# Attention phase of a small transformer tower: TensorE's thin matmuls placed between its dense ones, a second buffer for the transposed input, and a new order of stages on VectorE and ScalarE

## The chip, the cores and the metric

The kernel runs on one core of one Trainium2 chip. The metric is the device time of one execution in microseconds (us); the median of several executions stands for a kernel. TensorE multiplies matrices, VectorE and ScalarE work elementwise, GpSimd does a few tiny operations, and SyncE (SP in the profile) issues the DMA transfers, one after another in its own program order.

## The reference

Of the whole tower (token embedding, attention, a feed-forward layer with adapters, a second attention-like read and a quantized feed-forward layer) only the first attention layer matters here. It works on 32 images (batches) of 128 tokens and a class token, each row 1024 wide, with 8 heads of 16:

```python
h = h + _L0_attn_ref(_layernorm(h, axis=-1), Wqk_w, Wqk_b, Wv_w, Wv_b, Wo_w, Wo_b)

qk = (x @ Wqk_w.T + Wqk_b).reshape(b, n, H, E, 2)      # q and k interleaved
v = (x @ Wv_w.T + Wv_b).reshape(b, n, H, E)
scores = jnp.einsum('bhqd,bhkd->bhqk', q, k)
attn = jax.nn.softmax(scores, axis=-1) / jnp.asarray(HEAD_DIM ** 0.5, x.dtype)
out = jnp.einsum('bhsl,bhlv->bhsv', attn, v)
return out @ Wo_w.T + Wo_b
```

The phase also normalizes the result for the next layer and takes its mean over the tokens.

## The kernel before

`attend_phase` takes one batch (128 tokens on the 128 partitions, 1024 columns) at a time. The work of a batch is cut into stages, each a small function on one engine, and each engine runs its stages in a fixed list, written out by hand in its call of `pipeline`: a list of (stage, offset). In step i an engine goes once through its list and runs each stage for batch i + offset. Steps below 8 and from 28 on are written out, steps 8 to 27 are a loop of two steps. Semaphores join the engines; an engine that waits runs nothing behind the wait.

What a batch goes through, with its stage names: SP loads the embedded batch into `x0` (`load`, L728, two buffers); VectorE takes its mean and variance (`norm_a`, through the helper `stats`, L680 to L686); GpSimd takes the power; ScalarE normalizes (`norm_x`) and rounds to fp16 (`high`); VectorE takes the rest (`x_low`, L1116); SP transposes both parts by DMA (`turn_h`, `turn_l`, L740 and L745) into one buffer `xT`. TensorE projects q, k and v (`column`, L774 and L779). VectorE keeps v (`keep`, L1098 and L1101), ScalarE scales q and k (`keys`), TensorE makes the scores in two parts (`score0`, `score1`, L810), VectorE takes the top of each row (`softmax`, L1135 to L1144), ScalarE the exponentials (`exps`). TensorE transposes them (`turn_p`, L802) and multiplies by the values (`values`, L827); VectorE normalizes (`norm_o`, L1121 to L1130); TensorE turns the result (`turn_o`, L845), ScalarE and VectorE split it (`o_out`, `o_low`, L1111), TensorE projects it out (`out_project`, L854 to L857). VectorE adds this to a second copy of the input, `x0r`, that SP loads again (`residual`, L1089; `reload`, L734, two buffers). The sum `x1` is stored, normalized once more (`stats_1`, again through `stats`; `norm_1`; `high_1`; `low_1`, L1107), stored as an fp16 pair (`store_pair`, L753), and its mean over the tokens is taken by 16 thin matmuls, one column each (`mean_x`, L838 and L839; `mean_out`, L1153). Beside this, a quantizer of later weights runs on VectorE (`quantum`: L1072 to L1077 in even steps, L1080 in odd ones), ScalarE (`integers`) and SP (`quant_in`, L718, and `quant_out`, L724, each in every second step). In steps 0 to 7 SP also loads later weights (`ffn_in`, 1 MB a step).

The order on SP decides when a transfer is issued, and this list is not touched by the change:

```python
pipeline(sp, [(store_pair, -5), (load, 3), (turn_h, 1), (turn_l, 1), (store, -3), (reload, 0),
              (ffn_in, 0), (bias_rows, 0), (quant_out, -1), (quant_in, 1)], 8, 28)
```

`reload` of step i begins with `after(sp, s["x1"], b - 1)`: it may overwrite its `x0r` buffer only when `residual` has read the batch before last, and that `residual` is the one of VectorE's own step i. Behind `reload` in SP's order stand the quantizer's transfers and, in the next step, `store_pair` and `load`. The `norm_a` that reads this load is that of VectorE's step i + 1.

Of the kernel before, what the change touches and what calls it, by code (L numbers as in the profile page):

```python
# [23 lines left out]
F16 = mybir.dt.float16  # L24
# [6 lines left out]
KT = D // P  # L31
HEADS, HD = 8, 16
# [48 lines left out]
def capped(count):  # L81

    return min(count, B) if isinstance(count, int) else count
# [508 lines left out]
def attend_phase(nc, w, ident, carried, dram):  # L592

    with ExitStack() as ctx:
# [22 lines left out]
        st, mv, tick = sb("st", [P, 2, 6]), sb("mv", [P, 2]), sb("tick", [P, 1])  # L617
# [5 lines left out]
        xT = sb("xT", [P, KT, P])  # L623
        pair16 = xT[:].rearrange("p a b -> p (a b)").bitcast(F16).rearrange("p (k a b) -> p k a b", k=2, a=KT)
        eo, kus, kb = sb("eo", [P, 2]), sb("kus", [P, 2]), sb("kb", [P, 2])
# [3 lines left out]
        wop = sb("wop", [P, 2, D], F16)  # L629
# [9 lines left out]
        with ExitStack() as sub:  # L639
# [15 lines left out]
            xh, xlow = xp[:, 0:D], xp[:, D:2 * D]  # L655
            xTh, xTl = pair16[:, 0], pair16[:, 1]
            free = w["wqkv"][:].rearrange("p j t k -> p (j t k)")
# [30 lines left out]
            with nc.Block() as block:  # L688
                @block.sync
                def _(sp):  # L690
# [45 lines left out]
                    def turn_h(b, turn, k):  # L736
                        sp.wait_ge(s["ones16"], 1)
                        sp.wait_ge(s["xh"], b + 1)
                        sp.wait_ge(s["qkv"], b + 1)
                        sp.dma_start_transpose(xTh, xh).then_inc(s["xTh"], 16)  # L740

                    def turn_l(b, turn, k):
                        sp.wait_ge(s["ones16"], 1)
                        sp.wait_ge(s["xlow"], b + 1)
                        sp.dma_start_transpose(xTl, xlow).then_inc(s["xTl"], 16)  # L745

# [20 lines left out]
                def _(pe):  # L767
                    def column(b, j):
                        out = qkv[:, j, :] if j < 2 else vnew
                        for kt in range(KT):  # L770
                            for part in range(2):
                                l, r = ((wpair[:, part, j, kt, :], xTh[:, kt, :]) if j < 2 else
                                        (xTh[:, kt, :], wvp[:, part, kt, :]))
                                pe.matmul(out, l, r, start=(kt == 0 and part == 0), stop=False)  # L774
                        if j == 0:
                            pe.wait_ge(s["xTl"], 16 * (b + 1))
                        for kt in range(KT):
                            l, r = ((wpair[:, 0, j, kt, :], xTl[:, kt, :]) if j < 2 else (xTl[:, kt, :], wvp[:, 0, kt, :]))
                            last = pe.matmul(out, l, r, start=False, stop=(kt == KT - 1))  # L779
                        return last  # L780

                    def project_q(b, turn, k):
                        pe.wait_ge(s["xTh"], 16 * (b + 1))
                        if isinstance(b, int) and b == 0:
                            pe.wait_ge(s["wlow"], 1)
                        after(pe, s["qk"], b)
                        after(pe, s["mean"], b - 4)
                        column(b, 0)

                    def project_kv(b, turn, k):  # L790
                        column(b, 1)
                        after(pe, s["kv"], b)
                        after(pe, s["o2"], b - 1)
                        if isinstance(b, int) and b == 0:
                            pe.wait_ge(s["wlow"], 2)
                        column(b, 2).then_inc(s["qkv"], 1)

# [24 lines left out]

                    def values(b, turn, k):
                        pe.wait_ge(s["pT"], b + 1)
                        pe.wait_ge(s["kv"], capped(b + 2))
                        for h in range(HEADS):
                            last = pe.matmul(small[:, h * (HD + 1):(h + 1) * (HD + 1)], pT[:, h, :],  # L827
                                             vall[:, bass.ds(b, 1), :, h].rearrange("p a e -> p (a e)"),
                                             start=True, stop=True)
                        last.then_inc(s["pv"], 1)  # L830

# [14 lines left out]

                    def out_project(b, turn, k):
                        pe.wait_ge(s["aoTl"], b + 1)
                        if isinstance(b, int) and b == 0:
                            pe.wait_ge(s["wlow"], 3)  # L850
                            pe.wait_ge(s["bo3"], 48)
                        for half in range(2):
                            cols = slice(half * 512, half * 512 + 512)
                            pe.matmul(y[:, cols], aoTh[:], wop[:, 0, cols], start=True, stop=False)  # L854
                            pe.matmul(y[:, cols], aoTh[:], wop[:, 1, cols], start=False, stop=False)
                            pe.matmul(y[:, cols], aoTl[:], wop[:, 0, cols], start=False, stop=False)
                            last = pe.matmul(y[:, cols], ones3[:], bo3[:, cols], start=False, stop=True)  # L857
                        last.then_inc(s["y"], 1)
                    cT = w["class_xT"]
# [11 lines left out]
                    for c, flat in enumerate((w["flat_q"], w["flat_k"])):  # L871
                        for kt in range(KT):
                            last = pe.matmul(prologue["U"].rearrange("p (t c h) -> p t c h", t=KT, c=2)[:, kt, c, :],
                                             flat[:, kt * P:(kt + 1) * P], both[:, c, :], start=True, stop=True)
                    last.then_inc(s["U"], 1)
                    pipeline(pe, [(project_q, 0), (turn_o, -2), (project_kv, 0), (turn_p, -1), (out_project, -2), (score0, 0),
                                  (mean_x, -4), (score1, 0), (values, -1)], 8, 28)

                @block.scalar
                def _(act):  # L880
# [30 lines left out]
                    def keys(b, turn, k):  # L911
                        act.wait_ge(s["qkv"], b + 2)
                        after(act, s["s1"], b)
# [18 lines left out]
                    def sizes(b, turn, k):  # L932

                        if isinstance(b, int) and b >= B - KT:
                            if b == B - KT:
                                act.wait_ge(s["ffn"], 16 * (KT + KT + RT))
                            for t in range(2 * (b - B + KT), 2 * (b - B + KT) + 2):
# [5 lines left out]
                    act.wait_ge(s["consts"], 1)  # L943
                    pipeline(act, [(high_1, -4), (exps, -1), (o_out, -2), (keys, 0), (norm_x, 2), (p_out, -1), (norm_1, -3),
                                   (high, 2), (integers, 0), (sizes, -5)], 8, 28)
# [40 lines left out]
                def _(dve):  # L986
                    dve.memset(ones16[:], 1.0).then_inc(s["ones16"], 1)
                    dve.memset(tick[:], 0.0).then_inc(s["qkv"], 1)
                    go = Chain(dve, s["dve"])
# [106 lines left out]
                    def keep(b, turn, k):  # L1096
                        dve.wait_ge(s["qkv"], b + 2)
                        dve.scalar_tensor_tensor(cs[:, :, bass.ds(b, 1), :].rearrange("p c a h -> p c (a h)"),  # L1098
# [52 lines left out]
                    def mean_out(b, turn, k):  # L1151
                        dve.wait_ge(s["meant"], b + 1)
                        dve.tensor_scalar(mean[:, :, bass.ds(b, 1)], means.unsqueeze(2), 1.0 / X_SCALE, None, ALU.mult)\  # L1153
                           .then_inc(s["mean"], 1)
                    pipeline(dve, [(stats_1, -3), (o_low, -2), (low_1, -4), (keep, 0), (norm_a, 3), (prepare, 3), (quantum, 0),
                                   (residual, -2), (mean_out, -4), (softmax, 0), (norm_o, -1), (x_low, 2)], 8, 28)

# [984 lines left out]
```

## Time and profile before

| | |
|---|---|
| median of 3 runs (lowest to highest) | 1918.04 us (1918.02 to 1925.49) |
| the profiled execution | 1921.32 us, its span 1919.6 us |
| granted TensorE clock over the span | 0.898 of full |
| TensorE, VectorE, ScalarE busy, share of the span | 89%, 76%, 42% |
| the attention loop's stretch, 402.94 to 642.42 us (18 rounds) | 13.3 us a round |

A round is one step of the pipeline, from a batch's q projection to the next batch's. Work of an engine is counted from its instructions, so an engine that waits is not busy; the granted clock is the share of TensorE's full 2.4 GHz that the chip granted, averaged over a stretch in which it stands at either 1.2 or 2.4 GHz.

### The profile page before, as it was taken

How to read it: one execution, taken by the hardware profiler on the slowest of the kernel's cores; microseconds unless marked ns; L12 is line 12 of the kernel's file. 1: busy time of each engine (PE TensorE's matmuls, PEld its weight loads, DVE VectorE, ACT ScalarE, POOL GpSimd, SP SyncE). 2: the span in 40 equal slices, each digit the busy share in tenths (PEclk: the TensorE clock that was granted, in tenths of full speed). 3: DMA queues.
4: the chain of work that ended last, by engine and by line, in shares of the span. 5: the costliest groups of instructions: out<-in, count | busy, mean ns of one | idle time of the engine just before them, and what ended most of it. 6: DMA issues, size and time to landing. Idle time of an engine off the chain costs nothing. (4 is left out here: it accounts for less than half of the span.)

```text
span 1919.6 us, 36414 instructions
## 1 busy us (share of the span) xinstructions
PE 1700.9 (89%) x13835; PEld 1138.1 (59%) x13835; DVE 1451.4 (76%) x3102; ACT 813.3 (42%) x1339; POOL 165.2 (9%) x286
## 2 busy tenths in 40 slices
PE   2577988899999958899999999999999999999852
PEld 1466877687888846555556565655555555555411
DVE  7999766788888846267878787878787878787754
ACT  6699455577666753022323232323222222222210
POOL 1000011122212110000000000000000000000000
PEclk7798887789878865999999999999999999999966
DMA  1255489878777835332524242423333333333210
GB/s 47 64 144 123 127 224 234 232 232 230 229 213 227 228 119 110 88 77 62 105 62 100 66 94 70 88 76 85 80 81 84 76 88 73 91 73 94 48 41 14
DMA packets 353724, 220.58 MB, mean 115 GB/s; under 512 B 299872, under 2 KB 321648, under 8 KB 353648
## 3 DMA queue, kind: packets, MB, share of 16 engines
q1 hardware_dynamic: 353344, 219.42, 45.2%
q8 instruction: 49, 0.80, 0.2%
q10 hardware_dynamic: 304, 0.13, 0.1%
q14 instruction: 27, 0.22, 0.0%
HBM read 76.56 MB, written 71.64 MB: 77 GB/s over the span
## 5 line engine op out<-in xcount | busy, mean ns | idle before, releaser
L1773 ACT ACTIVATE tw_q<-tw_yb 128x1024 bf16<-128x1024 f32 x32 | 33.8, 1057 | 430.4 <-DVE tw_yb L1514 430.4
L1622 PE MATMUL tw_h<-w_quant,tw_qT 128*128 128x512 bf16 x512 | 119.1, 387 | 12.5 <-DMA tw_qT<-tw_q 6.8
L1690 PE MATMUL tw_h<-w_quant,tw_q2T 128*128 128x512 bf16 x512 | 120.4, 390 | 10.3 <-DMA tw_q2T<-tw_q 10.3
L774 PE MATMUL at_qkv<-at_xT,at_wpair 128*128 128x128 f16 x1024 | 101.6, 278 | 23.7 <-DVE at_mean L1153 23.0
L1785 POOL TENSOR_TENSOR tw_s<-tw_v,tw_mhalf 128x1 f32<-128x1 f32 x32 | 48.6, 1519 | 758.1 <-DVE tw_v L1525 758.1
L774 PEld LDWEIGHTS at_qkv<-at_xT,at_wpair 128*128 128x128 f16 x1024 | 95.6, 133 | 26.2 <-issue 21.5
L256 PE MATMUL tok_out<-w_ffn,tok_g 128*128 128x256 f32 x192 | 63.7, 416 | 41.4 <-DVE w_ffn L404 28.0
L1745 ACT ACTIVATE tw_hb<-tw_hb 128x1024 f32<-128x1024 f32 x32 | 33.8, 1057 | 156.5 <-DVE tw_hb L1875 156.5
L1611 PE MATMUL tw_y<-w_ffn,tw_xT 128*128 128x512 f16 x256 | 97.3, 380 | 0.0
L1612 PE MATMUL tw_y<-w_ffn,tw_xT 128*128 128x512 f16 x256 | 97.3, 380 | 0.0
L1678 PE MATMUL tw_y<-w_ffn,tw_uTh 128*128 128x512 f16 x256 | 97.2, 380 | 0.0
L1613 PE MATMUL tw_y<-w_ffn,tw_xT 128*128 128x512 f16 x256 | 97.0, 379 | 0.0
L1611 PE MATMUL tw_y<-w_ffn 128*128 128x512 f16 x256 | 97.0, 379 | 0.0
L1612 PE MATMUL tw_y<-w_ffn 128*128 128x512 f16 x256 | 97.0, 379 | 0.0
L1613 PE MATMUL tw_y<-w_ffn 128*128 128x512 f16 x256 | 97.0, 379 | 0.0
L1680 PE MATMUL tw_y<-w_ffn,tw_uTl 128*128 128x512 f16 x256 | 97.0, 379 | 0.0
L1679 PE MATMUL tw_y<-w_ffn,tw_uTh 128*128 128x512 f16 x256 | 97.0, 379 | 0.0
L1622 PEld LDWEIGHTS tw_h<-w_quant,tw_qT 128*128 128x128 bf16 x512 | 50.5, 99 | 76.4 <-DMA tw_qT<-tw_q 14.7
L1690 PEld LDWEIGHTS tw_h<-w_quant,tw_q2T 128*128 128x128 bf16 x512 | 51.1, 100 | 74.3 <-DMA tw_q2T<-tw_q 10.8
L1919 DVE TENSOR_SCALAR tw_sums<-tw_rrs 1x1 f32 (+1 forms) x32 | 4.5, 142 | 117.9 <-PE tw_ubank L1660 117.9
L1599 PE MATMUL tw_ubank<-w_ffn 128*128 128x128 f16 x512 | 87.9, 221 | 5.5 <-DMA w_ffn<-xp_scratch 3.5
L1600 PE MATMUL tw_ubank<-w_ffn 128*128 128x128 f16 x512 | 87.9, 221 | 0.0
(570 smaller groups left out, 5010.1 us busy)
## 6 DMA issues: line engine op xcount, KB each, us to landing
w_quant<-x_scratch SPq DMA_DIRECT2D x64, 512.0 KB, 4.1
x_scratch<-tok_st SPq DMA_DIRECT2D x64, 256.0 KB, 4.3
x_scratch<-w_quant SPq DMA_DIRECT2D x32, 512.0 KB, 2.9
xp_scratch<-w_quant SPq DMA_DIRECT2D x32, 512.0 KB, 4.3
tw_x<-x_scratch SPq DMA_DIRECT2D x32, 512.0 KB, 4.5
out<-tw_ob SPq DMA_DIRECT2D x32, 512.0 KB, 5.1
w_ffn<-in_L_ffn_w SPq DMA_DIRECT2D x32, 256.0 KB, 4.2
w_ffn<-in_L_ffn_W_org SPq DMA_DIRECT2D x8, 512.0 KB, 5.2
```

The costliest lines, as they stand in the source:

```text
L256: pe.matmul(out[i % 2][:, j, :], g1[i % 4][:, j].rearrange("p a b -> p (a b)"), ee[i % 4][:, j, :], start=True, stop=False)
L774: pe.matmul(out, l, r, start=(kt == 0 and part == 0), stop=False)
L1599: pe.matmul(ubank[:, j, :], hi, xT[odd][:, kt, :], start=(kt == 0), stop=False)
L1600: pe.matmul(ubank[:, j, :], hi, xT[odd][:, KT + kt, :], start=False, stop=False)
L1611: pe.matmul(y[:, cols], xT[odd][:, kt, :], hi, start=(kt == 0), stop=False)
L1612: pe.matmul(y[:, cols], xT[odd][:, kt, :], lo, start=False, stop=False)
L1613: pe.matmul(y[:, cols], xT[odd][:, KT + kt, :], hi, start=False, stop=False)
L1622: last = pe.matmul(h[:, cols], qT[:, kt, :], w["w1"][:, kt, cols], start=(kt == 0), stop=(kt == KT - 1))
L1678: pe.matmul(y[:, cols], uTh[:, j, :], hi, start=False, stop=False)
L1679: pe.matmul(y[:, cols], uTh[:, j, :], lo, start=False, stop=False)
L1680: last = pe.matmul(y[:, cols], uTl[:, j, :], hi, start=False, stop=(j == RT - 1))
L1690: last = pe.matmul(h[:, cols], q2T[:, kt, :], w["w3"][:, kt, cols], start=(kt == 0), stop=(kt == KT - 1))
```

## The change

It has five parts, all in `attend_phase`.

- The transposed input gets two buffers, in `c_room`, in turn. The start value of the semaphore `qkv` goes from 1 to 2, so a transpose waits for the v projection of the batch before the last one, not of the last one.
- The k projection signals by itself (`qkr`), and ScalarE's `keys` waits for that instead of the v projection.
- `project_kv`, `values` and `out_project` are cut in two; the bias matmuls of the output projection come first (`out_bias`), each half of the projection is a stage.
- TensorE's list is written in a new order, in which short and thin matmuls alternate with the projections.
- VectorE's and ScalarE's lists are written in a new order. On VectorE `residual` goes from the eighth place to the last, `keep` from the fourth to behind `norm_a` and `quantum`, and `x_low` ahead of `norm_o`.

```diff
-            xTh, xTl = pair16[:, 0], pair16[:, 1]
+            xT16 = [w["room"][:, k, :].bitcast(F16).rearrange("p (k a b) -> p k a b", k=2, a=KT) for k in range(2)]
...
-                        sp.dma_start_transpose(xTh, xh).then_inc(s["xTh"], 16)
+                        sp.dma_start_transpose(xT16[k][:, 0], xh).then_inc(s["xTh"], 16)
...
-                    def project_kv(b, turn, k):
-                        column(b, 1)
+                    def project_k(b, turn, k):
+                        column(b, 1, k).then_inc(s["qkr"], 1)
+
+                    def project_v(b, turn, k):
                         after(pe, s["kv"], b)
...
+                    def values_a(b, turn, k):
+                        pe.wait_ge(s["pT"], b + 1)
+                        pe.wait_ge(s["kv"], capped(b + 2))
+                        values(b, 0)
+
+                    def values_b(b, turn, k):
+                        values(b, 1).then_inc(s["pv"], 1)
...
-                    def out_project(b, turn, k):
+                    def out_bias(b, turn, k):
                         pe.wait_ge(s["aoTl"], b + 1)
...
-                    pipeline(pe, [(project_q, 0), (turn_o, -2), (project_kv, 0), (turn_p, -1), (out_project, -2), (score0, 0),
-                                  (mean_x, -4), (score1, 0), (values, -1)], 8, 28)
+                    pipeline(pe, [(project_q, 0), (project_k, 0), (turn_o, -2), (turn_p, -1), (score0, 0), (out_bias, -2),
+                                  (project_v, 0), (mean_x, -4), (score1, 0), (out_a, -2), (values_a, -1), (out_b, -2),
+                                  (values_b, -1)], 8, 28)
...
-                        act.wait_ge(s["qkv"], b + 2)
+                        act.wait_ge(s["qkr"], b + 1)
...
-                    pipeline(act, [(high_1, -4), (exps, -1), (o_out, -2), (keys, 0), (norm_x, 2), (p_out, -1), (norm_1, -3),
+                    pipeline(act, [(exps, -1), (high_1, -4), (keys, 0), (o_out, -2), (p_out, -1), (norm_x, 2), (norm_1, -3),
                                    (high, 2), (integers, 0), (sizes, -5)], 8, 28)
...
-                    dve.memset(tick[:], 0.0).then_inc(s["qkv"], 1)
+                    dve.memset(tick[:], 0.0).then_inc(s["qkv"], 2)
...
-                        dve.wait_ge(s["qkv"], b + 2)
+                        dve.wait_ge(s["qkv"], b + 3)
...
-                    pipeline(dve, [(stats_1, -3), (o_low, -2), (low_1, -4), (keep, 0), (norm_a, 3), (prepare, 3), (quantum, 0),
-                                   (residual, -2), (mean_out, -4), (softmax, 0), (norm_o, -1), (x_low, 2)], 8, 28)
+                    pipeline(dve, [(stats_1, -3), (o_low, -2), (low_1, -4), (norm_a, 3), (prepare, 3), (quantum, 0), (keep, 0),
+                                   (mean_out, -4), (softmax, 0), (x_low, 2), (norm_o, -1), (residual, -2)], 8, 28)
```

How the lists come out on the engines, first on VectorE. These rows of the kernel before are from the odd step of the loop, from `quantum` on (L1080); L1089 is `residual`, L1153 `mean_out`, L1135 to L1144 `softmax`, L1121 the first operation of `norm_o`. ISA rows carry no work of the engine.

```order
L1080 TENSOR_SCALAR w_ffn<-w_ffn,at_winv 128x1024
L1089 SCALAR_TENSOR_TENSOR w_quant<-at_y,at_yun,w_quant 128x1024
L1153 ISA
L1153 TENSOR_SCALAR at_mean<-at_qkv 128x8
L1135 TENSOR_REDUCE at_top<-at_scores 128x4
L1136 TENSOR_REDUCE at_top<-at_scores 128x4
L1140 TENSOR_TENSOR at_top<-at_cs,at_top 128x8
L1143 TENSOR_TENSOR w_small<-at_cs,at_top 128x8
L1144 TENSOR_SCALAR at_ntop<-at_top 128x8
L1121 TENSOR_TENSOR w_small<-w_small,at_vcs 128x136
```

The end of the same step on VectorE in the changed kernel, from the end of `softmax` (L1160, L1161) to the first operation of the next step (L679, `stats_1`); L1133 is `x_low`, L1138 to L1147 `norm_o`, L1106 `residual`.

```order
L1160 TENSOR_TENSOR w_small<-at_cs,at_top 128x8
L1161 TENSOR_SCALAR at_ntop<-at_top 128x8
L78 REGISTER_ALU
L1133 TENSOR_TENSOR w_quant<-at_xl,w_quant 128x1024
L1138 TENSOR_TENSOR w_small<-w_small,at_vcs 128x136
L1142 TENSOR_TENSOR at_o<-at_small,w_small 128x136
L1145 RECIPROCAL at_rs<-at_o 128x8
L1147 TENSOR_TENSOR at_ao<-at_o,at_rs 128x128
L1106 SCALAR_TENSOR_TENSOR w_quant<-at_y,at_yun,w_quant 128x1024
L103 REGISTER_ALU
L103 COMPARE_AND_BRANCH
L679 BN_STATS at_st<-w_quant 128x6
```

`residual` stood directly behind `quantum`; now `mean_out`, `softmax`, `x_low` and `norm_o` run ahead of it, and it is the last work of the step.

On TensorE, the start of a step of the loop before: q (at_qkv), the turned output (L845), k, v (at_small), the transposed exponentials (L802) and the output projection (L854 and on).

```order
L774 MATMUL at_qkv<-at_xT,at_wpair 128x128 x16
L779 MATMUL at_qkv<-at_xT,at_wpair 128x128 x8
L845 MATMUL at_y<-ident,at_ao 128x128
L774 MATMUL at_qkv<-at_xT,at_wpair 128x128 x16
L779 MATMUL at_qkv<-at_xT,at_wpair 128x128 x8
L774 MATMUL at_small<-at_wvp,at_xT 128x144 x16
L779 MATMUL at_small<-at_wvp,at_xT 128x144 x8
L802 MATMUL at_big<-ident,w_small 128x128 x8
L854 MATMUL at_y<-at_wop,at_aoTh 128x512
```

The start of a step in the changed kernel; L853 is the turned output, L804 the transposed exponentials, L812 `score0`, L862 the two bias matmuls.

```order
L774 MATMUL at_qkv<-c_room,at_wpair 128x128 x16
L779 MATMUL at_qkv<-c_room,at_wpair 128x128 x8
L774 MATMUL at_qkv<-c_room,at_wpair 128x128 x16
L779 MATMUL at_qkv<-c_room,at_wpair 128x128 x8
L853 MATMUL at_y<-ident,at_ao 128x128
L804 MATMUL at_big<-ident,w_small 128x128 x8
L812 MATMUL at_scores<-at_kEO,at_qT 128x128 x4
L862 MATMUL at_y<-at_bo,at_ones 128x512 x2
L774 MATMUL at_small<-at_wvp,c_room 128x144 x16
L779 MATMUL at_small<-at_wvp,c_room 128x144 x8
```

The turned output and `score0` moved to either side of the transposed exponentials, ahead of the v projection, and the output projection moved behind it, toward the end of the step.

## Rows read from the trace of the kernel before

**Rows 1.** Stretches: us, busy time (and count) of each engine, granted clock, DMA share, GB/s.

```profile
402.94:642.42 239.48, 227.94 (x2467) 195.71 (x2468) 201.02 (x509) 164.06 (x332) 50.60 (x108) 0.84 0.78 225
521.14:534.36 13.22, 10.92 (x140) 9.21 (x139) 10.35 (x28) 9.63 (x20) 2.92 (x6) 0.96 0.81 221
```

**Rows 2.** Waits of VectorE, 402.94 to 642.42: total us, times, longest.

```profile
DVE at_st L680 <- DMA w_quant<-x_scratch: 14.0, 12, 2.3
DVE at_cs L1098 <- PE at_small L779: 11.7, 9, 1.7
DVE at_o L1125 <- PE at_small L827: 3.7, 6, 1.3
```

**Rows 3.** Timeline of VectorE: start, us, operation: `residual` and a waiting `norm_a`, two rounds.

```profile
463.93 1.28 DVE L1089 SCALAR_TENSOR_TENSOR w_quant<-at_y,at_yun,w_quant 128x1024 f32<-128x1024 f32 x1
474.76 0.69 DVE L680 BATCH_NORM_STATS2 at_st<-w_quant 128x6 f32<-128x512 f32 x1 [1.99 <-DMA w_quant<-x_scratch]
478.31 1.28 DVE L1089 SCALAR_TENSOR_TENSOR w_quant<-at_y,at_yun,w_quant 128x1024 f32<-128x1024 f32 x1
488.07 0.69 DVE L680 BATCH_NORM_STATS2 at_st<-w_quant 128x6 f32<-128x512 f32 x1 [0.25 <-DMA w_quant<-x_scratch]
490.37 1.28 DVE L1089 SCALAR_TENSOR_TENSOR w_quant<-at_y,at_yun,w_quant 128x1024 f32<-128x1024 f32 x1
```

**Rows 4.** Timeline of SP's DMA issues: `reload` (L734), `load` (L728), two rounds.

```profile
465.38 0.34 SPq L734 DMA_DIRECT2D w_quant<-x_scratch  x1
469.34 0.35 SPq L728 DMA_DIRECT2D w_quant<-x_scratch  x1
479.78 0.35 SPq L734 DMA_DIRECT2D w_quant<-x_scratch  x1
482.37 0.35 SPq L728 DMA_DIRECT2D w_quant<-x_scratch  x1
```

**Rows 5.** Timeline of VectorE: first and twenty-seventh `residual`.

```profile
274.66 1.26 DVE L1089 SCALAR_TENSOR_TENSOR w_quant<-at_y,at_yun,w_quant 128x1024 f32<-128x1024 f32 x1
...
640.36 1.28 DVE L1089 SCALAR_TENSOR_TENSOR w_quant<-at_y,at_yun,w_quant 128x1024 f32<-128x1024 f32 x1
```

**Rows 6.** Timeline of VectorE: starts of stages in three rounds.

```profile
506.30 0.16 DVE L1153 TENSOR_SCALAR at_mean<-at_qkv 128x8 f32 x1
506.38 0.68 DVE L1135 TENSOR_REDUCE at_top<-at_scores 128x4 f32<-128x512 f32 x1
508.05 0.29 DVE L1121 TENSOR_TENSOR w_small<-w_small,at_vcs 128x136 f32<-128x136 f32 x1
...
515.07 0.23 DVE L1098 SCALAR_TENSOR_TENSOR at_cs<-at_small,at_uun,at_cb 128x16 f32 x1 [1.47 <-PE at_small L779]
515.51 0.69 DVE L680 BATCH_NORM_STATS2 at_st<-w_quant 128x6 f32<-128x512 f32 x1
...
521.13 0.29 DVE L1121 TENSOR_TENSOR w_small<-w_small,at_vcs 128x136 f32<-128x136 f32 x1
522.31 1.22 DVE L1116 TENSOR_TENSOR w_quant<-at_xl,w_quant 128x1024 f16<-128x1024 f32 x1
523.45 0.69 DVE L680 BATCH_NORM_STATS2 at_st<-w_quant 128x6 f32<-128x512 f32 x1
526.45 0.23 DVE L1098 SCALAR_TENSOR_TENSOR at_cs<-at_small,at_uun,at_cb 128x16 f32 x1
```

**Rows 7.** Landing of the transfers of L728, then of L734.

```profile
DMA to landing us min/median/max: 3.2/5.4/9.3
DMA to landing us min/median/max: 3.2/3.5/6.0
```

**Rows 8.** Timeline of TensorE: `values` in two rounds, two output matmuls of 512 columns.

```profile
475.84 1.96 PE L827 MATMUL at_small<-at_vall,at_pT 128*128 x16
491.49 2.94 PE L827 MATMUL at_small<-at_vall,at_pT 128*128 x16
...
699.48 0.63 PE L855 MATMUL at_y<-at_wop,at_aoTh 128*128 128x512 f16 x1
699.90 0.63 PE L856 MATMUL at_y<-at_wop,at_aoTl 128*128 128x512 f16 x1
```

More of the change, by code:

```diff
@@ L623, in attend_phase @@
         xT = sb("xT", [P, KT, P])
-        pair16 = xT[:].rearrange("p a b -> p (a b)").bitcast(F16).rearrange("p (k a b) -> p k a b", k=2, a=KT)
         eo, kus, kb = sb("eo", [P, 2]), sb("kus", [P, 2]), sb("kb", [P, 2])
@@ L744, in turn_l @@
                         sp.wait_ge(s["xlow"], b + 1)
-                        sp.dma_start_transpose(xTl, xlow).then_inc(s["xTl"], 16)
+                        sp.dma_start_transpose(xT16[k][:, 1], xlow).then_inc(s["xTl"], 16)
                     def store(b, turn, k):
@@ L767, in _, with column @@
                 def _(pe):
-                    def column(b, j):
+                    def column(b, j, k):
+                        xTh, xTl = xT16[k][:, 0], xT16[k][:, 1]
                         out = qkv[:, j, :] if j < 2 else vnew
@@ L787, in project_q @@
                         after(pe, s["mean"], b - 4)
-                        column(b, 0)
-                    def project_kv(b, turn, k):
-                        column(b, 1)
+                        column(b, 0, k)
+                    def project_k(b, turn, k):
+                        column(b, 1, k).then_inc(s["qkr"], 1)
+                    def project_v(b, turn, k):
                         after(pe, s["kv"], b)
@@ L795, in project_kv @@
                             pe.wait_ge(s["wlow"], 2)
-                        column(b, 2).then_inc(s["qkv"], 1)
+                        column(b, 2, k).then_inc(s["qkv"], 1)
                     def turn_p(b, turn, k):
@@ L821, in score1, with values @@
                         pairs(b, 1)
[L823 to L826, printed above, removed]
+                    def values(b, part):
+                        for h in range(4 * part, 4 * part + 4):
                             last = pe.matmul(small[:, h * (HD + 1):(h + 1) * (HD + 1)], pT[:, h, :],
@@ L829, in values @@
                                              start=True, stop=True)
-                        last.then_inc(s["pv"], 1)
+                        return last
+                    def values_a(b, turn, k):
[4 more added lines that the diff above has]
+                        values(b, 1).then_inc(s["pv"], 1)
                     def mean_x(b, turn, k):
@@ L853, in out_project, with out_half, out_a, out_b @@
                             cols = slice(half * 512, half * 512 + 512)
[L854 to L858, printed above, removed]
+                            pe.matmul(y[:, cols], ones3[:], bo3[:, cols], start=True, stop=False)
+                    def out_half(half):
+                        cols = slice(half * 512, half * 512 + 512)
+                        pe.matmul(y[:, cols], aoTh[:], wop[:, 0, cols], start=False, stop=False)
+                        pe.matmul(y[:, cols], aoTh[:], wop[:, 1, cols], start=False, stop=False)
+                        return pe.matmul(y[:, cols], aoTl[:], wop[:, 0, cols], start=False, stop=True)
+                    def out_a(b, turn, k):
+                        out_half(0)
+                    def out_b(b, turn, k):
+                        out_half(1).then_inc(s["y"], 1)
                     cT = w["class_xT"]
```

## The prediction

> **What bounds the kernel now.** The change touches the attention loop alone, so I read that stretch. The table of stretches [rows 1] says that over 18 rounds TensorE is busy 227.94 of 239.48 us and VectorE 201.02, at a mean granted clock of 0.84. By busy time TensorE looks like the limit. The second row speaks against it: in a round with a granted clock of 0.96, nearly always 2.4 GHz, TensorE is busy only 10.92 us, and the round still lasts 13.22, as long as the mean (239.48 / 18 = 13.3). A full clock does not shorten a round, so something else holds it.
>
> VectorE's waits show what [rows 2]: in 12 of 18 rounds `norm_a` (L680) waits for the load of its batch, 14.0 us together, and in 9 `keep` (L1098) waits for the v projection, 11.7 us. The load comes late for a reason that the timelines of VectorE and of SP's queue show when laid side by side [rows 3, 4]. `residual` starts at 478.31 and lasts 1.28. SP, which has stood at `reload`, issues it at 479.78, 0.19 behind the end. Behind it go the quantizer's transfer and `store_pair`, then `load`, at 482.37. `norm_a`, which waits, starts at 488.07, and the next `residual` at 490.37. The steps are 1.47 + 2.59 + 5.70 + 2.30 = 12.06 us, the whole distance from one `residual` to the next. The round ahead of it closes in the same way: 463.93, `reload` 465.38, `load` 469.34, `norm_a` 474.76, `residual` 478.31, thus 1.45 + 3.96 + 5.42 + 3.55 = 14.38. The two make 13.22 a round, the mean again. So the loop is bound by a ring: `residual` frees a buffer, SP passes `reload` and so reaches `load`, the load lands, `norm_a` runs, `quantum` runs, `residual` runs. What VectorE does between `residual` and the next `norm_a` (`mean_out`, `softmax`, `norm_o`, `x_low`, `stats_1`, `o_low`, `low_1`, `keep`) lies beside the transfer and costs the ring nothing.
>
> **The change, part by part.** The new order of VectorE moves `residual` to the end of its step. SP's order stays, so the ring stays too, but between `norm_a` and `residual` now also stand `keep`, `mean_out`, `softmax`, `x_low` and `norm_o`. Their costs are taken from start to start [rows 6]: `keep` 515.07 to 515.51, 0.44; `mean_out` 506.30 to 506.38, 0.08; `softmax` 506.38 to 508.05, 1.67; `norm_o` 521.13 to 522.31, 1.18; `x_low` 522.31 to 523.45, 1.14. Together 4.51 us, all of it work that was hidden by the transfer and now has no cover. Behind `residual` only `stats_1`, `o_low` and `low_1` are left to hide the load, 523.45 to 526.45 = 3.0 us, against 0.2 + 2.59 + 5.4 that the load needs. VectorE must stand some 5 us in every round at `norm_a`, and everything behind waits with it.
>
> The ring runs from the first `residual` (step 2) to the 27th (step 28, behind which nothing is loaded): 274.66 to 640.36, 26 rounds [rows 5]. 26 x 4.51 = +117 us.
>
> Four corrections, each with both ends:
> - In every second round SP reached `load` 3.96 us behind `reload`, not 2.59 [rows 4], since `quant_in` moves more bytes and waited for ScalarE's `integers`. With `residual` later that is long done, so 0 to 1.37 us fall away. The bytes stay in the queue, so I take 0.5, thus 13 x 0.5 = -6 (0 to -18).
> - In 6 of 18 rounds `norm_a` did not wait [rows 2], about 9 of 26: there the ring had slack, and 4.51 is too much. The slack is between 0 and the mean wait of the other rounds, 14.0 / 12 = 1.2. I take 0.6: -5 (0 to -11).
> - With the second transpose buffer the transposes and the store of x1 go out right behind `load`, no longer just ahead of `reload`; the queue is emptier when the next burst comes. Before, a store issued 1 to 2 us ahead of `reload` could hold it up by at most about that; I take 0.2, since the load's own burst stays: -5 (0 to -26).
> - `norm_o` needs the last `values`, and these now stand with half of the output projection behind `keep`. At the low level `values` take 2.94 us, and 1.96 at the high one [rows 8]; three output matmuls take 3 x 0.42 = 1.3 at the low one, half of that at the high one. So TensorE needs 2.6 to 4.2 us from `keep` on, and VectorE reaches the wait after 0.08 + 1.67 + 1.14 and the 0.29 of its first operation, 3.2. That is 0 to 1.0 us late. TensorE will have stood idle before, which speaks for the low level in part of the rounds: 0.3, thus +8 (0 to +26).
>
> The other edits I cost at nothing. The k projection's own signal lets `keys` start earlier, but VectorE's `softmax` is what needs the scores, and it will be held by `norm_a` ahead of it. The second buffer frees transposes that the projection did not wait for in this loop: among VectorE's and TensorE's waits of rows 2's view none is on them. The number of matmuls and their shapes is the same. If the ring were gone, these edits would be worth what rival two says.
>
> Sum: 117 - 6 - 5 - 5 + 8 = +109 us. The profiled execution took 1921.32, so 2030 by its own time; the median of the runs is 3.3 lower, and I predict 2027 us. With every correction at its favourable end the sum is 117 - 18 - 11 - 26 = +62, at the unfavourable one 117 + 26 = +143: 1980 to 2061 for this case.
>
> **Where the landing comes from.** The load takes 5.4 us to land in the median and the reload 3.5, though both move 512 KB [rows 7]; the load stands behind the reload, the quantizer's transfer and `store_pair` of the same burst. I take it that this order, not other traffic, makes the difference. The Trainium skill says in DMA: Bandwidth & Descriptors, section Queues, rings and completion order, that each DMA engine takes descriptors in the order of its ring, which agrees with 5.4 against 3.5 and speaks against rival one; by it the sum stays as it is.
>
> **Rival one: the queue is quiet and the load lands early.** With rounds of 17 us the bytes per us fall by a quarter. If the load then landed like the reload, 3.5 us instead of 5.4 to 5.7, some 2.0 us a round would come back: 109 - 26 x 2.0 = +57, 1975 us. For it speaks that the store leaves the burst; against it that the burst itself is unchanged. Chance 10%.
>
> **Rival two, faster: the engines' work sets the round.** The lists would then do what a reader hopes for: VectorE waits no more for v, since `keep` comes later, and TensorE's short pieces fill its gaps. VectorE's waits are (14.0 + 11.7 + 3.7) / 18 = 1.6 us a round [rows 2]; without them 26 x 1.6 = -42, 1876 us. It decides from the point where the load lands within 3.0 us of `residual`. Against it: 0.2 + 2.59 pass before the load is even issued [rows 3, 4], and the fastest landing of all is 3.2 [rows 7]. It needs a ring that I have misread. Chance 5%. The Trainium skill, in TensorE: Matmul & The Clock Gate, section Loop structure matters more than you think, lets the clock depend on how matmuls are strung together, and its advice is the strongest argument for spreading the thin ones. The 0.96 round of 13.22 us in the trace says that a full clock alone does not help here, and with longer waits at `norm_a` the same rule would lower the clock.
>
> **Rival three: TensorE becomes the bound at the low level.** Its work in a round is 239.48 x 0.84 / 18 = 11.2 us at full clock. At 1.2 GHz that would be 22 us if all of it scaled, and 16.8 if all scaled like `values` (2.94 / 1.96 = 1.5) [rows 8]. A round of the ring is 14.07 + 4.2 = 18.3, so a TensorE that stays low most of the time could take 19.5: 26 x 1.2 = +31 more, 2058 to 2065 us. Against it: a busy TensorE has got its clock back within a round so far. Chance 8%.
>
> **How the numbers follow.** The ring with 4.51 us more gets 74%, rival one 10%, rival three 8%, rival two 5%, and 3% that the time stays (a compensation that I do not see). About half a per cent, 10 us, is what a measurement of this kernel tells from no change. Slower is then 0.74 + 0.10 + 0.08 = 0.92, no change 0.03, faster 0.05. The range 1972 to 2064 takes in nearly all of the first case, rival one and half of rival three; outside are rival two, no change, half of rival three and some of the edges, just under two in ten.
>
> **What the changed profile would show.** Right: the longest of VectorE's waits is at the first operation of `norm_a`, 3 to 6 us in every round, on the load's DMA; SP's `reload` is issued 0.2 us behind each `residual`, which is the last work of VectorE's step; the distance of two `residual` is 16 to 19 us in the loop; `keep` no longer waits for v; TensorE and VectorE are busy a smaller share. Wrong: `norm_a` starts without a wait, `load` is issued ahead of `residual`, or the rounds stay at 13 us. A landing of 3.5 us would show rival one; a `norm_o` that waits for `values` by more than 1 us in most rounds, rival three. The forecast falls if SP does not really stand at `reload`, or if a landing shrinks more than the queue's order allows.

## The result, and the profile after

The changed kernel takes 2077.31 us (median of 4 runs, 2074.83 to 2084.61) against 1918.03 before: 1.0838 times as long, 95% interval 1.0816 to 1.086. The direction was forecast, the size was not: +159 us where +109 stood, outside the range's upper end of 2064.

The first view to read is again the distance between two `residual` (L1106 after). The timeline of VectorE in the changed kernel, with the first and the 27th, and between them two rounds with `norm_a` (L679) that waits; columns are start, duration, operation, and in brackets the idle time and what ended it:

```profile
275.57 1.28 DVE L1106 SCALAR_TENSOR_TENSOR w_quant<-at_y,at_yun,w_quant 128x1024 f32<-128x1024 f32 x1
...
544.93 1.28 DVE L1106 SCALAR_TENSOR_TENSOR w_quant<-at_y,at_yun,w_quant 128x1024 f32<-128x1024 f32 x1
...
555.14 0.69 DVE L679 BATCH_NORM_STATS2 at_st<-w_quant 128x6 f32<-128x512 f32 x1 [3.67 <-DMA w_quant<-x_scratch]
...
558.97 0.18 DVE L1170 TENSOR_SCALAR at_mean<-at_qkv 128x8 f32 x1
...
561.83 0.29 DVE L1138 TENSOR_TENSOR w_small<-w_small,at_vcs 128x136 f32<-128x136 f32 x1
564.11 0.30 DVE L1142 TENSOR_TENSOR at_o<-at_small,w_small 128x136 f32<-128x136 f32 x1 [1.98 <-PE at_small L827]
...
564.95 1.28 DVE L1106 SCALAR_TENSOR_TENSOR w_quant<-at_y,at_yun,w_quant 128x1024 f32<-128x1024 f32 x1
...
574.87 0.69 DVE L679 BATCH_NORM_STATS2 at_st<-w_quant 128x6 f32<-128x512 f32 x1 [3.20 <-DMA w_quant<-x_scratch]
...
583.00 1.28 DVE L1106 SCALAR_TENSOR_TENSOR w_quant<-at_y,at_yun,w_quant 128x1024 f32<-128x1024 f32 x1
...
797.31 1.28 DVE L1106 SCALAR_TENSOR_TENSOR w_quant<-at_y,at_yun,w_quant 128x1024 f32<-128x1024 f32 x1
```

The 26 rounds take 797.31 - 275.57 = 521.7 us, against 365.7 before [rows 5]: +156.0, so the whole loss lies in the ring. SP's queue in the same rounds, `reload` (L733) and `load` (L727):

```profile
546.38 0.34 SPq L733 DMA_DIRECT2D w_quant<-x_scratch  x1
...
549.49 0.35 SPq L727 DMA_DIRECT2D w_quant<-x_scratch  x1
...
566.42 0.35 SPq L733 DMA_DIRECT2D w_quant<-x_scratch  x1
...
569.02 0.36 SPq L727 DMA_DIRECT2D w_quant<-x_scratch  x1
```

The ring closes as it did before [rows 3, 4]: 544.93, `reload` 1.45 later, `load` 3.11 later, `norm_a` 5.65 later, the next `residual` 9.81 later, together 20.02 us; the other round is 1.47 + 2.60 + 5.85 + 8.13 = 18.05. What grew is the last term, from 3.55 and 2.30.

Stretches of the changed kernel (us, busy time and count of each engine, granted clock, DMA share, GB/s): the one that [rows 1] shows of before, and the time in which TensorE runs the values.

```profile
402.94:642.42 239.48, 182.52 (x1676) 157.19 (x1677) 141.80 (x362) 115.37 (x233) 25.94 (x75) 0.74 0.53 153
558.90:564.10 5.20, 4.72 (x22) 4.07 (x23) 3.16 (x9) 3.23 (x10) 0.00 (x0) 0.50 0.00 0
```

In the same 239 us VectorE is busy 141.80 us and not 201.02, the DMA engines carry 153 GB/s and not 225, and the granted clock fell from 0.84 to 0.74: some 12 rounds fit into it and not 18, and everything waits more. VectorE's waits over 19 rounds, 429.16 to 797.31 (total, times, longest):

```profile
DVE at_st L679 <- DMA w_quant<-x_scratch: 68.4, 19, 4.3
DVE at_aoTl L1128 <- ACT at_aoTh L926: 40.5, 19, 2.6
DVE at_o L1142 <- PE at_small L827: 35.7, 19, 2.0
```

`norm_a` waits for the load in every round, 3.6 us on average; `keep` no longer waits for v, as said. `o_low`'s 2.1 us cost nothing, since the load is later still; the some 5 us of standing that the prediction put at `norm_a` are these 3.6 and 2.1. The third row is the one that the prediction had small: `norm_o` waits for the values, 1.9 us a round in the mean.

### The profile page after: what moved, and what is told of

Same layout as the page of the kernel before. It is cut to its first block and busy times, and to the rows that moved or that the text cites. A ratio compares the mean times of both kernels' runs of the same rounds, so it can differ in the third digit from the quotient of the medians.

```text
span 2074.2 us, 36343 instructions
## 1 busy us (share of the span) xinstructions
PE 1738.2 (84%) x13774; PEld 1176.3 (57%) x13835; DVE 1453.5 (70%) x3102; ACT 816.8 (39%) x1339; POOL 146.9 (7%) x286
## 5 line engine op out<-in xcount | busy, mean ns | idle before, releaser
L827 PE MATMUL at_small<-at_vall,at_pT 128*128 (+1 forms) x512 | 105.3, 346 | 134.4 <-DVE at_vall L1118 134.4
L827 PEld LDWEIGHTS at_small<-at_vall,at_pT 128*128 128x128 f32 x512 | 109.4, 304 | 159.5 <-issue 155.9
L679 DVE BATCH_NORM_STATS2 at_st<-w_quant 128x6 f32<-128x512 f32 x64 | 44.4, 694 | 120.7 <-DMA w_quant<-x_scratch 118.7
L1639 PE MATMUL tw_h<-w_quant,tw_qT 128*128 128x512 bf16 x482 | 112.9, 388 | 17.3 <-DMA tw_qT<-tw_q 10.2
L1707 PE MATMUL tw_h<-w_quant,tw_q2T 128*128 128x512 bf16 x481 | 111.4, 385 | 12.0 <-DMA tw_q2T<-tw_q 10.3
L774 PE MATMUL at_qkv<-c_room,at_wpair 128*128 128x128 f16 x1024 | 110.7, 292 | 0.5 <-DMA c_room<-w_quant 0.5
L774 PEld LDWEIGHTS at_qkv<-c_room,at_wpair 128*128 128x128 f16 x1024 | 104.5, 141 | 0.7 <-DMA c_room<-w_quant 0.6
L1616 PE MATMUL tw_ubank<-w_ffn 128*128 128x128 f16 x512 | 88.7, 222 | 5.8 <-DMA w_ffn<-xp_scratch 3.7
```

The lines of the kernel that those rows point to most:

```text
L1616: pe.matmul(ubank[:, j, :], hi, xT[odd][:, kt, :], start=(kt == 0), stop=False)
L1639: last = pe.matmul(h[:, cols], qT[:, kt, :], w["w1"][:, kt, cols], start=(kt == 0), stop=(kt == KT - 1))
L1707: last = pe.matmul(h[:, cols], q2T[:, kt, :], w["w3"][:, kt, cols], start=(kt == 0), stop=(kt == KT - 1))
```

## The experiments

The ring of each kernel, from the start of its first `residual` to that of its 27th in the profiled execution, stands beside its time, since head and tail of the phase (the tail: from the 27th `residual` to the last) move by some us on their own. Ratios are to the runs of before on the same chip, whose medians were 1917 to 1922 us:

| kernel | median us (runs) | ratio to before, 95% interval | ring, us |
|---|---|---|---|
| before | 1918.03 (4) | | 365.7 |
| changed | 2077.31 (4) | 1.0838 (1.0816 to 1.086) | 521.7 |
| 1 changed, reload a step earlier | 1905.41 (5) | 0.9925 (0.9894 to 0.9957) | 352.2 |
| 2 before, reload a step earlier | 1904.59 (7) | 0.9919 (0.9891 to 0.9946) | 351.3 |
| 3 before, residual last | 2027.57 (4) | 1.057 (1.0531 to 1.0609) | 462.2 |
| 4 changed, keep ahead of norm_a | 2030.08 (4) | 1.0568 (1.0528 to 1.0609) | 464.3 |
| 5 changed, 52 extra matmuls | 2066.25 (4) | 1.0777 (1.0752 to 1.0801) | 503.3 |
| 6 changed, load ahead of store_pair | 2062.44 (4) | 1.0754 (1.073 to 1.0777) | 503.0 |
| 7 as 1, low_1 ahead of o_low | 1909.11 (10) | 0.9957 (0.9936 to 0.9979) | 356.4 |
| 8 as 2, keep late | 1925.2 (10) | 1.0038 (1.002 to 1.0055) | 367.9 |
| 9 changed, transposes held as before | 2084.92 (4) | 1.0851 (1.0817 to 1.0885) | 514.5 |
| 10 as 9, load ahead of store_pair | 2069.65 (4) | 1.0782 (1.0748 to 1.0817) | 502.8 |
| 11 changed, 120 or 52 extra matmuls | 2069.03 (4) | 1.0787 (1.0747 to 1.0827) | 490.9 |
| 12 as 1, quantum behind softmax | 1927.5 (10) | 1.004 (1.0012 to 1.0068) | 361.7 |

The theory: the ring `residual`, `reload`, `load`, `norm_a` sets the round, and whatever VectorE runs between `norm_a` and `residual` lengthens it. The main rival: TensorE's new order and its lower clock do.

**1. Open the ring.** `reload` moves one step earlier, so that SP passes it on a `residual` of the step before.

```diff
-(store, -3), (reload, 0),
+(store, -3), (reload, -1),
```

> The changed kernel, with reload one step earlier in SP's list (offset -1 for 0), so that the load behind it no longer waits for the residual of the same step. Theory (the ring residual, reload, load, norm_a sets the round): norm_a's wait, 3.6 us a round in the changed kernel, goes to nearly 0, and the time falls by at least 26 x 3.6 = 94 us, to 1985 us or lower. Rival one (TensorE's new order and its lower clock set the round, norm_a's wait only fills the gap): norm_a waits less, norm_o and keep wait more, the time stays above 2040 us. Rival two (the transposes, now issued right behind the load, slow its landing): the load still lands 5 to 6 us behind its issue, but early, as in the theory; the two differ in the sixth experiment.

It took 1905.41 us, 172 less than the changed kernel, with all its five parts in place. VectorE's waits in it, 440 to 620 us:

```profile
DVE at_aoTl L1128 <- ACT at_aoTh L926: 14.4, 7, 2.6
DVE at_o L1142 <- PE at_small L827: 6.2, 6, 1.4
DVE at_st L679 <- DMA w_quant<-x_scratch: 2.5, 6, 0.7
```

`norm_a`'s wait is nearly gone, 2.5 us in some 13 rounds where the changed kernel has 36.0 in the same stretch. The ring was the cause; the rival (above 2040) is out. Opened, it gives back more than `norm_a`'s waits: those at `norm_o`, which lay in it too, fell from 16.5 us in the stretch to 6.2, though more rounds fit into it.

**2. The same edit on the kernel before.**

> The kernel before, with the same edit of SP's list alone. Theory: the ring bound this kernel too; norm_a's waits of 14.0 us in 18 rounds go, and with them up to 1.6 us a round, 1880 to 1905 us. Rival (the ring was only one of several limits of equal length; TensorE's clock or VectorE's wait for v take over): 1910 to 1918 us.

1904.59 us, 0.8% under before. The ring did bound that kernel, but by little: 14.4 us of its 365.7, of which 9.9 come from the first 6 rounds and 4.5 from the 20 of the loop. `keep`'s wait for v remains (10.6 us in 180). So before, several limits were nearly of one length, and the forecast's lower half was too hopeful.

**3. Only `residual` moved, in the kernel before.**

```diff
-(residual, -2), (mean_out, -4), (softmax, 0), (norm_o, -1), (x_low, 2)]
+(mean_out, -4), (softmax, 0), (norm_o, -1), (x_low, 2), (residual, -2)]
```

> The kernel before, with residual alone moved to the end of VectorE's list; TensorE, ScalarE, buffers and everything else as before. Theory: mean_out, softmax, norm_o and x_low come into the ring, 0.08 + 1.67 + 1.18 + 1.14 = 4.07 us, 26 x 4.07 = 106, less 0 to 20 for slack and SP's shorter wait: 2004 to 2024 us. Rival (the loss comes from TensorE's new order, or from the second buffer): within 15 us of 1918.

2027.57 us, 106 above the before of the same chip (1921.6) and 4 over the upper end that I had expected; the ring grew by 96.5, which is 3.7 a round against 4.07 in the sum. This one move makes 62% of the ring's loss, without TensorE's new order, the second buffer or anything else. VectorE's waits in it, 440 to 620 us:

```profile
DVE at_cs L1098 <- PE at_small L779: 23.7, 11, 3.1
DVE at_st L680 <- DMA w_quant<-x_scratch: 31.4, 11, 3.7
```

`keep` still waits for v here, ahead of `norm_a`, but that lies beside the load. There is no row for `norm_o`.

**4. `keep` back ahead of `norm_a`, in the changed kernel.**

```diff
-(low_1, -4), (norm_a, 3), (prepare, 3), (quantum, 0), (keep, 0),
+(low_1, -4), (keep, 0), (norm_a, 3), (prepare, 3), (quantum, 0),
```

> The changed kernel, with keep moved ahead of norm_a in VectorE's list, so that the values need not wait for norm_a's load. Theory (norm_o's wait for the values, 1.9 us a round where I had put 0.3, comes from keep, which releases the values only behind norm_a and quantum): keep's 0.44 and that wait leave the ring, 26 x 1.9 to 2.3 = 50 to 61 us less, 2016 to 2028 us. Rival (TensorE reaches the values late whatever releases them): norm_o still waits over 1 us, the time falls by 11 us at most.

2030.08 us, 2 over what I had expected; the ring fell by 57.4 us (expected 50 to 61), the time by 47, as the tail took 64.4 us and not 58.9 and the ring began 7 us later. VectorE's waits, 440 to 620 us:

```profile
DVE at_st L679 <- DMA w_quant<-x_scratch: 43.0, 11, 4.2
DVE at_cs L1115 <- PE at_small L779: 14.1, 11, 1.3
```

`norm_o`'s row has disappeared. With `keep` in its old place the ring is 464.3 us, that of experiment 3 (462.2) within 2: so `residual`'s new place costs about 96 us and `keep`'s new place about 57, and the rest of the change, taken together, next to nothing in the ring. That is a net figure, and `keep`'s 57 are measured with TensorE's new order in place; no run has `residual` last and `keep` late with TensorE's old order.

**5 and 11. Is it the clock that makes the values late?** Extra matmuls, whose results nobody reads, fill TensorE's wait for `keep`, first 52, then 120 in the steps with the long `quantum`.

```diff
                     pe.wait_ge(s["pT"], b + 1)
+                    for _ in range(52):
+                        pe.matmul(big[:, 0, :], wop[:, 0, 0:P], wop[:, 0, P:2 * P], start=True, stop=True)
                     pe.wait_ge(s["kv"], capped(b + 2))
```

> The changed kernel, with 52 extra matmuls of 128 columns (into a PSUM bank that nobody reads then; the output is as before) where TensorE stands and waits for keep, ahead of its wait. Theory (the values and half the output projection take 4.7 us behind keep and not 2.6, because TensorE has stood idle before them and runs at 1.2 GHz): the granted clock between keep and the last values rises from 0.50 toward 1.0, they take 2.6 to 3.5 us, norm_o's wait of 1.9 us falls to 0 to 0.7, 26 x 1.2 to 1.9 = 31 to 49 us less, 2028 to 2046 us. Rival (the late values come from their length and their semaphores, not from the clock): norm_o waits as before, 2070 us or more, since the extra matmuls can only delay.

> The fifth experiment with 120 extra matmuls in the steps with the long quantum, where 52 ended 4.8 us before keep, and 52 in the others. Theory (the clock at which the values run sets norm_o's wait): the long rounds win what the others won in the fifth, 1.8 us, so that both stand at 0 to 0.5 us of waiting for the values; 26 x 1.5 to 1.9 = 39 to 49 us under the changed kernel's 2077, 2028 to 2038 us. Rival (the gain of the short rounds there was at the cost of the long ones): no less than the 2066 of the fifth.

2066.25 and 2069.03 us: by time both missed their forecasts. The ring shows part of the reason: it fell by 18.4 and 30.8 us, and some of that was lost again outside it (in 5 the ring begins 5.5 us later and the tail behind it is 4.9 longer, in 11 7.8 and 11.9). VectorE's wait for the values, 440 to 620 us, in the changed kernel, then in 5, then in 11:

```profile
DVE at_o L1142 <- PE at_small L827: 16.5, 9, 2.0
```

```profile
DVE at_o L1144 <- PE at_small L827: 8.6, 5, 1.9
```

```profile
DVE at_o L1144 <- PE at_small L827: 8.5, 8, 1.9
```

In 5 the wait vanished in every second round, where the fillers reached up to `keep`, and stayed at 1.1 to 1.9 in the others, where TensorE still stood 4.2 to 4.8 us. One of the rounds without a wait, on TensorE, from the start of the values to the start of the next q projection, and its stretch:

```profile
575.39 1.06 PE L827 MATMUL at_small<-at_vall,at_pT 128*128 x8 [0.43 <-DVE at_vall L1120]
...
577.75 1.05 PE L774 MATMUL at_qkv<-c_room,at_wpair 128*128 128x128 f16 x16
```

```profile
575.39:577.90 2.51, 2.51 (x22) 2.25 (x23) 2.44 (x6) 1.49 (x6) 0.23 (x2) 1.00 0.00 0
```

At a granted 1.00 the values and the output matmuls between them take 2.36 us; in the changed kernel, at 0.50, they take 4.53 (shown in the next section). The 2.2 us between the two are more than `norm_o`'s whole wait. In 11 the wait came to about half in total, but not because the clock explains only half: in four of the five steps of the stretch with 120 extra matmuls these ran past the end of `keep`, so that the values began 1.0 to 2.4 us behind it, at a granted 1.00; in the steps with 52, TensorE still stood 2.3 to 2.9 us, and the values ran at 0.50 to 0.90. The granted clock of the stretch went from 0.75 to 0.87 and 0.91. So the low clock is the whole of the wait in the rounds in which a filler of the right length took it away; no run does so in every round.

**6, 9 and 10. What sets the landing of the load?** In 6, `load` stands ahead of `store_pair`. In 9, the start value of `qkv` is 1 again, so the transposes follow some 3 to 4 us behind the load and not 0.5. In 10 both.

```diff
-[(store_pair, -5), (load, 3), (turn_h, 1), (turn_l, 1),
+[(load, 3), (store_pair, -5), (turn_h, 1), (turn_l, 1),
...
-dve.memset(tick[:], 0.0).then_inc(s["qkv"], 2)
+dve.memset(tick[:], 0.0).then_inc(s["qkv"], 1)
...
-dve.wait_ge(s["qkv"], b + 3)
+dve.wait_ge(s["qkv"], b + 2)
```

> The changed kernel, with load ahead of store_pair in SP's list, so that 512 KB less stand ahead of the load in the queue. Theory (the load lands 5.8 us behind its issue because of what the same burst put ahead of it): it is issued 0.6 us earlier and lands about 1.1 us sooner behind its issue, as store_pair's landing of 5.1 stands to the reload's 3.4, thus 1.7 us a round, 26 x 1.7 = 44 us less, about 2033 us (2022 to 2050). Rival (the transposes that are now issued right behind the load slow it): the landing stays at 5.8, only the issue's 0.6 us are won, 2060 us or more.

> The changed kernel, with the start value of qkv at 1 again (and keep's wait to match), so that SP holds a transpose until the v projection of the batch before it, as in the kernel before; the two buffers stay. The transposes then go out some 3 us later, not right behind the load. Theory (formed after the sixth experiment: the load shares the DMA engines with whatever is issued behind it too, the transposes above all): the load lands in 4.8 to 5.2 us, not 5.8, norm_a waits 0.6 to 1.0 us less, 2050 to 2062 us. Rival (only what stands ahead of the load counts): the landing stays at 5.8, 2070 us or more.

> The ninth experiment with load ahead of store_pair as well. Theory (transfers in flight share): 0.6 us from the earlier issue and a little from the landing, 2030 to 2050 us. Rival (with the transposes away the queue's order rules, and store_pair's 512 KB are out of the load's way): the load lands in about 4.1 us and the time comes to 2025 us or less.

6 won 15 us, the 0.6 us a round by which the load is issued earlier and no more. 9 lost 8 (its ring won 7, but began 12 us later), 10 came to 2069.65. The landing of the load's transfers in the changed kernel, then in 6, 9 and 10 (least, median, most):

```profile
DMA to landing us min/median/max: 3.2/5.8/9.7
```

```profile
DMA to landing us min/median/max: 3.3/5.9/8.8
```

```profile
DMA to landing us min/median/max: 3.5/5.8/8.5
```

```profile
DMA to landing us min/median/max: 3.3/5.9/8.8
```

The median does not move, neither with 512 KB less ahead of the load nor with the transposes issued later. Both my explanations fell; that the load shares the engines with what else is in flight, ahead or behind, would fit. Stretches from the issue of a load to its landing, in the changed kernel and in 6:

```profile
549.49:555.03 5.54, 4.67 (x63) 3.35 (x61) 1.42 (x2) 3.68 (x5) 0.00 (x0) 1.00 1.04 298
```

```profile
538.07:544.16 6.09, 5.83 (x74) 4.46 (x71) 1.42 (x2) 4.49 (x7) 0.35 (x2) 0.98 0.97 263
```

That is 1.65 and 1.60 MB, about three times the load's own 512 KB in either order. No run isolates this, and it stays open.

**7, 8 and 12. A faster version.** With the ring open, 7 puts `low_1` ahead of `o_low`, 8 takes the kernel before with `keep` late, 12 puts `quantum` behind `softmax`.

> The changed kernel with the reload one step earlier (first experiment) and, on VectorE, low_1 ahead of o_low, which waited 1.0 us a round there for ScalarE's aoTh. Theory (with the ring open, VectorE's own work and its waits for the turned output and the values set the round): low_1's 1.2 us fill that wait, 26 x 0.5 to 1.0 = 13 to 26 us under the first experiment's 1905, 1880 to 1893 us. Rival (the round is TensorE's by now): out_bias waits longer for o_low, and the time stays at 1900 to 1912 us.

> The kernel before with the reload one step earlier (second experiment) and keep behind norm_a and quantum, the change's place for it, but residual, x_low and TensorE's order as they were. Theory: keep's wait for v, 0.75 us a round in the second experiment, is filled by norm_a: 26 x 0.4 to 0.75 = 10 to 20 us under its 1905, 1885 to 1895 us. Rival (the values wait for keep as they do in the changed kernel): norm_o waits by as much as keep did, 1900 us or more.

> The changed kernel with the reload one step earlier (first experiment) and quantum behind softmax on VectorE, so that keep and softmax come up to 1.9 us earlier. Theory (with the ring open, the values' wait for keep, 0.8 us a round there, and norm_o's for the values, 0.4, are what is left of the change's cost): 10 to 25 us under the first experiment's 1905, 1880 to 1895 us. Rival (the round is then set by VectorE's own work and by loads and stores): 1900 to 1910 us.

All three missed. In 7 `o_low`'s wait halved (6.5 us), but `norm_o` waits 8.6 and the scores come late. In 8 `keep`'s wait went, and waits for the output projection (7.5), the values (7.1) and loads (13.2) came in its place. In 12 `norm_o`'s wait went (0.2), and `norm_a` waits 14.8 for its load again. Each moved a wait. The fastest kernels remain 1 and 2, 0.8% under before and level with each other: with `reload` early, the change as a whole wins nothing that can be measured and loses nothing.

## Why the prediction was wrong, point by point

- **What bounds the kernel.** Right: the ring. Its four terms close to the round in the changed kernel too, and opening it took 172 us away (experiment 1).
- **What the move adds.** Right in size. The 4.51 us a round were the sum of `keep`, `mean_out`, `softmax`, `norm_o` and `x_low`. From `norm_a` to `residual` the rounds shown went from 3.55 to 9.81 and from 2.30 to 8.13; without the wait at `norm_o` (1.98, 1.47) that is +4.28 and +4.36. Experiment 3 gives 3.7 for the four stages that it moves, where the sum had 4.07.
- **The fourth correction, `norm_o`'s wait for the values: this step failed.** It was put at 0 to 1.0 us a round and taken as 0.3, +8 us; it measured 35.7 / 19 = 1.9, about +49. Experiment 4, which takes the cause away, gives back 57 with `keep`'s own 0.44 x 26 = 11. The excess of 41 is nearly all of the 47 us by which the ring missed its 109.
- **Why it failed.** Two terms of the price were missing or too small, and the low level was given too little weight. TensorE after the end of `keep`, in the round from 544.93 on:

```profile
559.38 1.89 PE L827 MATMUL at_small<-at_vall,at_pT 128*128 x8 [4.97 <-DVE at_vall L1118]
561.11 0.59 PE L866 MATMUL at_y<-at_wop,at_aoTh 128*128 128x512 f16 x1
561.49 0.63 PE L867 MATMUL at_y<-at_wop,at_aoTh 128*128 128x512 f16 x1
561.92 0.63 PE L868 MATMUL at_y<-at_wop,at_aoTl 128*128 128x512 f16 x1
562.34 1.72 PE L827 MATMUL at_small<-at_vall,at_pT 128*128 x8
563.91 1.87 PE L774 MATMUL at_qkv<-c_room,at_wpair 128*128 128x128 f16 x16
```

  VectorE goes on at 558.97 and reaches its wait at 561.83 + 0.29, 3.15 us later; the sum had 3.2. TensorE starts 0.41 behind 558.97, works from 559.38 to 563.91, 4.53, where the low level had been priced at 4.2, and `norm_o` starts another 0.20 later, at 564.11. 5.14 less 3.15 is, to 0.01, the 1.98 of the row. I had left out both handovers between the engines, 0.6 us. The price was 0.3 too low: the three output matmuls take 1.23, as priced, but the two halves of the values take 1.73 + 1.57 = 3.30, where I had put 2.94. I had read the row of 2.94 [rows 8] as the low level, and it is a mixture; in the kernel before, its stretch and that of a round nearer to the low level are

```profile
491.49:494.43 2.94, 2.94 (x20) 2.94 (x19) 2.04 (x8) 2.94 (x5) 0.00 (x0) 0.63 0.76 279
573.90:577.29 3.39, 3.39 (x20) 3.39 (x19) 1.91 (x6) 3.39 (x7) 0.00 (x0) 0.54 0.76 255
```

  And I had taken the low level for part of the rounds. TensorE had stood 3.0 to 5.6 us at `keep` in each of the 19 rounds, and in 16 of them it ran the whole piece at 0.50, that is 1.2 GHz (0.57 to 0.61 in the other three, which waited 1.2 to 1.5 us). The Trainium skill, in TensorE: Matmul & The Clock Gate, section Loop structure matters more than you think, has TensorE go cold over a long DMA wait between matmuls. The trace agrees: the wait here is for `keep`, which stands behind the load, and 0.50 follows on its 4.97 us.
- **The other three corrections** (-16 together, -0.6 a round) came out right in total, partly by luck: 5.93 us a round in the loop (386.0 - 267.5 over 20) are 4.51 + 1.88 - 0.46. SP reached `load` 3.11 us behind `reload` in the round with `quant_in` instead of 3.96, so 0.85 fell away there and not 0.5. Against this the emptier queue was to shorten the round by 0.2 and did not: from `load` to `norm_a` the rounds shown went from 5.42 and 5.70 to 5.65 and 5.85, and the landing's median grew from 5.4 to 5.8. What the slack took is not measured by itself.
- **The landing.** The size was right, its reason was not: I laid 5.4 against 3.5 to what the burst puts ahead of the load, and experiments 6 and 10 took 512 KB from there without a change. The rule of the Trainium skill that I had named for it (DMA: Bandwidth & Descriptors, section Queues, rings and completion order) is that each DMA engine takes descriptors in the order of its ring. In these runs a place further ahead in that order did not make the landing shorter (5.9 us in 6 and 10, 5.8 in the changed kernel).
- **The rivals.** One: the queue did get quieter, 153 GB/s, and the load did not land earlier. Two fell. The prediction also said that without the ring the other edits would be worth rival two's gain; experiment 1 opens the ring and takes 1905 us and not 1876, level with the kernel before under the same edit, so they added nothing. Three named the sign that appeared, a `norm_o` that waits more than 1 us in most rounds, but not its reason: TensorE is no bound when it waits 4.3 us a round for `keep` (82.6 us in 19 rounds). It was late because it was released late and then worked at 1.2 GHz: with `keep` early (experiment 4), or at the full clock (experiment 5), `norm_o` does not wait.

## What to carry to other kernels

Follow each transfer from the instruction that frees its buffer, through all that stands ahead of it in the issuing queue, to the instruction that reads it: if that closes to the length of a round, work that is moved into the ring costs nearly its full time, and work beside it nothing while the transfer covers it. When a step goes behind another on one engine, ask what it releases on a second engine, add both handovers, and price that engine at the clock that it has after standing, from a row whose granted clock stands wholly at that level. If the order has to change, look whether one entry of the issuing queue can move with it: here one offset was worth 172 us of 159 lost.

## What the runs showed of the hardware that I had not expected

- A 512 KB load landed 5.8 to 5.9 us behind its issue in four arrangements of the transfers around it, while one of the same size at the front of the burst landed in 3.4 us (median of L733 in the changed kernel).
- After a stand of 5 us TensorE ran the next 4.5 us wholly at 1.2 GHz (granted 0.50), although 0.74 was the mean of the stretch; with the stand filled by matmuls that nobody needs, the same piece ran at 1.00 in 2.36 us, and the wait for it vanished in the rounds in which they reached to its end (experiment 5).
